# Means packed per run of edges and expanded by one-hot matmuls, with the gate computed one edge stage later

## The edit

The first layer's weights are folded together in the preparation (`W1` by `W2` plus one), so that the running sums need only a turn. In the first edge stage the scatter by GpSimd goes: one-hot matrices made by VectorE pick the last edge of each run, six matmuls pack the picked rows densely (130 columns: the mean, the first edge, the node's number), ScalarE copies them out, and the SP queue stores them in two ordered halves to a row that is read from a register. The first node stage loads 128 packed rows for each tile, from a start that is also read from a register, makes a one-hot matrix by the node's numbers, and expands means, first edges and the bias by matmuls. The gate's matmuls and its copy move to the third edge stage, which loads `edge_attr_32` in place of the gate; its store and load go. The node tables are kept in the order of the tiles, the indices are rearranged on the chip, and the last node stage stores `out` by rows of 512 bytes. The store of zeros for the means goes; the preparation gains the search for the starts.

```diff
-            act.dma_start(scratch["mean"].rearrange("(p r) d -> p (r d)", p=P).rearrange("p (s c) -> p s c", s=S),
-                         zero[:, :].unsqueeze(1).broadcast_to([P, S, TILES * MEAN_COLS])).then_inc(zeroed, 16)
...
+            for n, part, placed in ((idx_all, idx_part, idx_placed), (keys, keys_part, keys_placed)):
+                dve.tensor_scalar(placed[:, :], n[:, :], P - 1, 2, ALU.bitwise_and, ALU.logical_shift_left)
+                done(dve.tensor_scalar(part[:, :], n[:, :], 7, TILES - 1, ALU.logical_shift_right, ALU.bitwise_and))
+                done(dve.tensor_tensor(placed[:, :], placed[:, :], part[:, :], ALU.add))
+                done(dve.tensor_scalar(part[:, :], n[:, :], 9, 9, ALU.logical_shift_right, ALU.logical_shift_left))
+                done(dve.tensor_tensor(placed[:, :], placed[:, :], part[:, :], ALU.add))
+            dve.sem_inc(places_made, 1)
...
+            dve.sem_inc(search_made, 1)
+            dve.tensor_scalar(starts_tab[:, 0:TILES], runs[:, ::P], -1.0, None, ALU.add)
+            for h in range(HALVES):
+                half = slice(h * HALF, (h + 1) * HALF)
+                end = dve.tensor_scalar(place_last[:, half], runs[:, half], runs[:, h * HALF:h * HALF + 1], 1.0,
+                                        ALU.subtract, ALU.add)
+            done(end)
...
+            dve.wait_ge(near_in, TILES * 16)
+            for t in range(TILES):
+                done(dve.tensor_scalar(below[:, 0:P], near[0:S, t, 0:P], block_first[0:S, t:t + 1], None, ALU.is_lt))
+                done(dve.tensor_tensor_reduce(spare[:, 0:P], below[:, 0:P], near[0:S, t, P:2 * P], 1.0, 0.0, ALU.mult,
+                                              ALU.max, runs_ahead[:, t:t + 1]))
+            dve.tensor_copy(starts_tab[:, TILES:2 * TILES], runs_ahead[:, :])
...
         @block.sync
         def _(sp):
+            def place_half(j, u, begins, h):
+
+                if not (isinstance(j, int) and j == 0 and h == 0):
+                    sp.wait_ge(placed, (j * HALVES + h) * 16)
+                sp.dma_start(run_rows(scratch["mean_runs"], begins[2 * h], HALVES),
+                             at(packed, u)[:, HALVES * h:HALVES * h + HALVES, :]).then_inc(placed, 16)
+
...
+                j = i - 7
+                if live(j, S):
+                    begins = starts_of(nc, k, j, 0, TILES)
+                    sp.wait_ge(packed_ready, j + 1)
+                    place_half(j, u - 7, begins, 0)
...
-                j = i - 4
-                if live(j, S):
-                    pool.wait_ge(res_ready, j + 1)
-                    pool.sem_inc(pool_turn, 1)
-                    scatter(pool, scratch["mean"], at(res, u), at(row, u), size.rows - 1, at(scattered, u))
...
+                    dve.wait_ge(at(row_in, u - 2), moved(j, u - 2))
+                    if begun(j - 2):
+                        dve.wait_ge(pack_done, j - 1)
+                    for t in range(TILES):
+                        wide = P * (1 + t % HALVES)
+                        ins = dve.tensor_scalar(at(pick, u - 2)[:, t // HALVES, P * (t % HALVES):P * (t % HALVES) + wide],
+                                                k.place_row[:, 0:wide],
+                                                at(row, u - 2)[:, LAST_SLOT * TILES + t:LAST_SLOT * TILES + t + 1].bitcast(F32),
+                                                None, ALU.is_equal)
+                    ins.then_inc(pick_ready, 1)
+                if live(i, S):
...
+                if live(j, S):
+                    dve.tensor_copy(at(res, u - 2)[:, :, D:RUN_COLS].rearrange("p t n -> p n t"),
+                                    at(row, u - 2)[:, FIRST_EDGE * TILES:(DST + 1) * TILES].bitcast(F32).rearrange(
+                                        "p (n t) -> p n t", t=TILES))
                     dve.wait_ge(out_done, j + 1)
-                    dve.wait_ge(at(row_in, u - 2), moved(j, u - 2))
-                    if begun(j - 4):
-                        dve.wait_ge(at(scattered, u - 2), moved(j - 4, u - 2, TILES))
-                    dve.tensor_copy(at(res, u - 2)[:, :, D], at(row, u - 2)[:, 3 * TILES:4 * TILES].bitcast(F32))
...
+                j = i - 3
+                if live(j, S):
+                    act.wait_ge(pack_done, j + 1)
+                    if begun(j - 2):
+                        act.wait_ge(placed, (j - 1) * HALVES * 16)
+                    for b in range(HALVES):
+                        ins = act.activation(at(packed, u - 3)[:, HALVES * b:HALVES * b + HALVES, :], ps_c[b][:, :, :],
+                                             ACT.Copy)
+                    ins.then_inc(packed_ready, 1)
+                if live(i, S):
...
-                    act.activation(at(gate, u)[:, :, :], ps_g[:, :, :], ACT.Copy).then_inc(gate_ready, 1)
...
+                j = i - 3
+                if live(j, S):
+                    pe.wait_ge(res_ready, j + 1)
+                    pe.wait_ge(pick_ready, j + 1)
+                    if begun(j - 1):
+                        pe.wait_ge(packed_ready, j)
+                    for b in range(HALVES):
+                        low, high = HALVES * b, HALVES * b + 1
+                        pe.matmul(ps_c[b][:, 0, :], at(pick, u - 3)[:, b, 0:P], at(res, u - 3)[:, low, :], start=True,
+                                  stop=False)
+                        pe.matmul(ps_c[b][:, 0, :], at(pick, u - 3)[:, b, P:2 * P], at(res, u - 3)[:, high, :],
+                                  start=False, stop=True)
+                        ins = pe.matmul(ps_c[b][:, 1, :], at(pick, u - 3)[:, b, 2 * P:3 * P],
+                                        at(res, u - 3)[:, high, :], start=True, stop=True)
...
                     for t in range(TILES):
-                        ins = pe.matmul(at(ps_r, u)[:, t, :], at(run, u)[:, t * P:(t + 1) * P], k.w2_plus_one[:, :],
-                                        start=True, stop=True)
+                        ins = pe.transpose(at(ps_r, u)[:, t, :], at(run, u)[:, t * P:(t + 1) * P], k.ident[:, :])
...
-                    for t in range(TILES):
-                        ins = pe.matmul(ps_g[:, t, :], at(edge32, u)[:, t * P:(t + 1) * P], k.w_edge[:, :],
-                                        start=True, stop=True)
-                    ins.then_inc(gate_done, 1)
...
-                    if begun(i - 4):
-                        sp.wait_ge(biased_ready, i - 3)
-                    sp.dma_start(flat(at(mean, u)), rows_of(scratch["mean"], i)).then_inc(at(mean_in, u), 16)
+                    begins = starts_of(nc, k, i, TILES, TILES)
+                    if begun(i - 4):
+                        sp.wait_ge(mean_done, i - 3)
+                    for t in range(TILES):
+                        sp.dma_start(at(mean, u)[:, t, :], scratch["mean_runs"][bass.ds(begins[t], P), :]
+                                     ).then_inc(at(mean_in, u), 16)
...
+        def _(pe):
+            def body(i, u):
+                if live(i, S):
+                    pe.wait_ge(pick_ready, i + 1)
+                    if begun(i - 2):
+                        pe.wait_ge(first_edge_ready, i - 1)
+                    for t in range(TILES):
+                        ins = pe.matmul(at(ps_f, u)[:, t:t + 1], at(pick, u)[:, t, :], at(mean, u)[:, t, D:D + 1],
+                                        start=True, stop=True)
+                    ins.then_inc(first_done, 1)
+                    if begun(i - 2):
+                        pe.wait_ge(leaky_ready, i - 1)
+                    for t in range(TILES):
+                        pe.matmul(at(ps_m, u)[:, t, :], at(pick, u)[:, t, :], at(mean, u)[:, t, 0:D], start=True,
+                                  stop=False)
+                        ins = pe.matmul(at(ps_m, u)[:, t, :], k.ones32[:, :], k.b2_row[:, t, :], start=False, stop=True)
+                    ins.then_inc(mean_done, 1)
+            run_steps(pe, body, S, 0)
...
+                    dve.tensor_tensor(at(local, u)[:, :], at(mean, u)[:, :, D + 1],
+                                      k.block_at[:, bass.ds(i, 1), :].rearrange("p a t -> p (a t)"), ALU.subtract
+                                      ).then_inc(local_ready, 1)
+                    dve.wait_ge(local_ready, i + 1)
+                    if begun(i - 2):
+                        dve.wait_ge(mean_done, i - 1)
+                    dve.tensor_tensor(at(pick, u)[:, :, :],
+                                      k.place_row[:, 0:P].unsqueeze(1).broadcast_to([P, TILES, P]),
+                                      spread(at(local, u)[:, :], P), ALU.is_equal).then_inc(pick_ready, 1)
+                if live(i - 2, S):
...
-                j = i - 1
+                if live(i, S):
+                    act.wait_ge(mean_done, i + 1)
+                    if begun(i - 2):
+                        act.wait_ge(leaky_ready, i - 1)
+                    act.activation(at(sloped, u)[:, :, :], at(ps_m, u)[:, :, :], ACT.Copy, scale=SLOPE
+                                   ).then_inc(sloped_ready, 1)
...
```

(47 more changed lines are left out.)

354 lines of the change are left out of this document (223 added, 131 removed).

## The computation

```python
h = jnp.maximum(_layernorm(x), 0.0)
# layer 0: mean of messages per destination node
msg = jnp.concatenate([h[src], edge_attr_128], axis=-1) @ W1 + b1
msg_sum = jax.ops.segment_sum(msg, dst, num_segments=N)
deg = jax.ops.segment_sum(jnp.ones((dst.shape[0],), msg.dtype), dst, num_segments=N)
node_msg = msg_sum / jnp.maximum(deg, 1.0)[:, None]
out = node_msg + (node_msg @ W2 + b2)
x = x + jnp.where(out >= 0, out, RRELU_EVAL_SLOPE * out)
# layer 1: attention over the edges of a node, two batch norms, feed forward
# layer 2 (h is the normed x again)
proj_edge = (h @ W_node)[dst]
proj_radial = edge_attr_32 @ W_edge          # the gate
m_node = jax.ops.segment_sum(proj_edge * proj_radial, src, num_segments=N)
x = x + _layernorm(jnp.concatenate([h @ W_center, m_node], axis=-1) @ W_concat, ln_weight, ln_bias)
# layer 3: one matrix per relation, mean per relation and node
```

## Where the time went without the edit

| what | value |
|---|---|
| median of 3 runs | 6711.58 us |
| the profiled execution's own time, its span | 6721.36 us, 6719.6 us |
| preparation | 0 to about 130 us, VectorE busy 102.88 us |
| first edge stage | about 130 to 1143 us, GpSimd busy 766.12 us, TensorE 641.16 us |
| first node stage | about 1143 to 1665 us, DMA engines busy 0.85 |
| third edge stage | about 3920 to 4930 us, granted TensorE clock 0.85 |
| store of the zeros for the means | 25,284 KB, one issue |

### Its profile

One profiled execution on the slowest core, in us unless ns is written; L12 is line 12 of the kernel. 1 busy time (PEld: TensorE's weight loads), 2 busy tenths in 40 slices (PEclk: granted clock), 3 DMA queues, 4 the chain that ended last, 5 costly groups with the idle time before them and its releaser, 6 DMA issues. The chain is left out here.

```text
span 6719.6 us, 77949 instructions
## 1 busy us (share of the span) xinstructions
PE 3941.8 (59%) x14034; PEld 2355.2 (35%) x14034; DVE 4125.8 (61%) x11066; ACT 2268.9 (34%) x4611; POOL 4402.3 (66%) x3737
## 2 busy tenths in 40 slices
PE   1665764000577777658966667777720048788876
PEld 1444442000344444434445544444410013333332
DVE  7333333666688888674455566666659976666664
ACT  1333333333344334335556521111123332222222
POOL 2777776777677777600057756666665568888887
PEclk9678666555787788758977678888865568888888
DMA  7444444887222222195467755555546633333333
GB/s 225 117 123 123 127 131 143 267 263 247 66 55 58 62 64 65 54 401 175 153 219 232 227 139 101 104 102 101 103 117 213 213 108 43 43 43 43 43 43 37
DMA packets 767166, 872.41 MB, mean 130 GB/s; under 512 B 212895, under 2 KB 425587, under 8 KB 767105
## 3 DMA queue, kind: packets, MB, share of 16 engines
q1 hardware_dynamic: 440656, 453.86, 23.4%
q0 software_dynamic: 200704, 185.92, 15.5%
q10 hardware_dynamic: 125744, 231.99, 9.4%
HBM read 452.69 MB, written 464.35 MB: 136 GB/s over the span
## 5 line engine op out<-in xcount | busy, mean ns | idle before, releaser
L544 POOL DMA_INDIRECT at_first_table<-n_h,n_first_edge x784 | 811.7, 1035 | 825.1 <-ACT n_h L226 587.8
L552 POOL DMA_INDIRECT sum_table<-e_res,e_target x392 | 660.3, 1684 | 382.9 <-DMA sum_table<-e_res,e_target 120.7
L1961 PE MATMUL e_m<-e_by_rel,rel_w 128*128 128x512 f32 x1568 | 807.5, 675 | 0.0
L552 POOL DMA_INDIRECT out<-e_res,e_target x392 | 619.0, 1579 | 133.9 <-issue 107.5
L1090 PE MATMUL e_hs<-ident,e_hs 128*128 128x128 f32 x392 | 93.1, 381 | 827.9 <-DMA e_hs<-h_table,e_idx 827.9
L544 POOL DMA_INDIRECT att_table<-e_res,e_row x392 | 460.7, 1175 | 140.0 <-issue 139.7
L536 POOL DMA_INDIRECT e_x<-x,e_idx x392 | 378.9, 967 | 242.1 <-DMA e_idx<-idx 123.1
L536 POOL DMA_INDIRECT e_hs<-h_table,e_idx x392 | 410.2, 1046 | 131.9 <-issue 119.2
L1961 PEld LDWEIGHTS e_m<-e_by_rel,rel_w 128*128 128x128 f32 x1568 | 331.5, 217 | 425.1 <-issue 425.1
L1898 DVE SCALAR_TENSOR_TENSOR e_by_rel<-e_y,e_part_t 128x512 f32<-128x512 f32 x784 | 477.6, 681 | 0.0
L544 POOL DMA_INDIRECT mean_table<-e_res,e_row x392 | 390.3, 996 | 119.6 <-issue 108.3
(11 more groups left out here) (242 smaller groups left out, 10731.9 us busy)
## 6 DMA issues: line engine op xcount, KB each, us to landing
x_table<-n_x ACTq DMA_DIRECT2D x294, 256.0 KB, 3.2
e_hd<-at_first_table SPq DMA_DIRECT2D x196, 256.0 KB
n_x<-x_table SPq DMA_DIRECT2D x196, 256.0 KB
mean_table<-prep_zero ACTq DMA_DIRECT2D x1, 25284.0 KB
n_mean<-mean_table SPq DMA_DIRECT2D x98, 258.0 KB
e_edge<-edge128T SPq DMA_DIRECT2D x98, 256.0 KB
at_first_table<-e_zero SPq DMA_DIRECT2D x98, 256.0 KB, 2.1
gate_table<-e_gate ACTq DMA_DIRECT2D x98, 256.0 KB, 3.5
```

What stands on the lines that cost most here:

```text
L544: pool.indirect_dma_start(out=table, out_offset=bass.IndirectOffsetOnAxis(ap=idx[:, t:t + 1], axis=0), in_=tile[:, t, :], in_offset=None, ...
L552: pool.indirect_dma_start(out=table, out_offset=bass.IndirectOffsetOnAxis(ap=idx[:, t:t + 1], axis=0), in_=tile[:, t, :], in_offset=None, ...
L1961: ins = pe.matmul(flat(at(ps_m, u - 1)), k.rel_w[:, r, :], at(by_rel, u - 1)[:, r, :], start=(r == 0), stop=(r == RELS - 1))
```

## Measured

Run time went up by 4.3%.

The kernel became slower: 7003.36 us (6994.83 to 7023.68, 8 runs) against 6720.46 us (6707.39 to 6723.93, 8 runs) for the kernel before on the same chip, a ratio of 1.0428 with a 95% interval of 1.0415 to 1.0441.

What follows compares the result with a forecast made beforehand. It took a TensorE and ScalarE chain to bound the first edge stage, GpSimd's scatter the node stage, VectorE the preparation; 17 + 30 + 25 + 8 = 80 us, taken as 60, gave 6770 us, range 6650 to 6880.

Steps and rivals of the forecast that it cites:

- The first edge stage: First edge stage: without GpSimd's scatter another chain takes over and the change lengthens it; 1030 us against 1013, 17 us more.
- a chain over TensorE and ScalarE: First edge stage: turns, sums, message matmuls, ScalarE's copy, root, norm; about 8.9 us a step, 11.0 after the change.
- the packing: First edge stage: a turn (1.1 us) plus six packing matmuls instead of four, 2.85 us, replaces the W2 matmul (1.9 us).
- a rise of TensorE's clock: First edge stage: TensorE, idle for less of the step, gets more than 0.72, bringing the step to some 10.5 us.
- the way to a faster kernel: First edge stage: clock 0.85, some 9.4 us a step, 90 us less, kernel about 6670 us; faster has chance 0.3.
- The preparation: Preparation: bound by VectorE, not the store of zeros; some thirty further operations and the starts' round trip add about 25 us.
- The node stage: First node stage: held by GpSimd's scatter, which stays; smaller loads and a path over TensorE and ScalarE add 30 us.
- The gate: Third edge stage: the moved gate mostly fits into TensorE's waits, 5 to 10 us more, entered as 8.
- The sum: Whole kernel: 17 + 30 + 25 + 8 = 80 us more, taken as 60 because the chain may overlap better.

## Looking back

### Why the prediction was wrong on the node stage and the gate, and right on the first edge stage

The main cause: in the first node stage TensorE, which had done nothing there, became the engine that the stage waits for, because the expansion's matmuls over 128 rows and the bias matmuls over 1 row take turns. The stage went from 568.9 to 772.4 us, 203 of the kernel's 286 us (profiled spans of 6719.6 and 7005.6 us). With the same bias computed over 128 rows of 1/128 the kernel took 6887.66 us instead of 7003.36 and the stage 636.2 us: 136 us are that alternation, with some 20 of them perhaps from a higher granted clock that came along (0.65 after 0.50). Without the bias matmuls at all it took 6824.52 us and the stage 576.5 us: 196 us are the bias matmuls in all. The second cause is the moved gate: with it alone moved, the third edge stage took 65 us more, because loads were released beside the adds that the stage waits for.

- **The first edge stage: right in the mechanism, close in the size partly by luck.** The prediction said that GpSimd's scatter, though it set the pace, could go and save nothing, since a chain over TensorE and ScalarE lay close behind and the packing lengthens it: 17 us more. The stage took 5.3 us less (1011.7 against 1017.0). GpSimd's busy time halved from 766.12 to 372.80 us and turned into waiting. The chain was reckoned at 11.0 us a step, and a rise of TensorE's clock was to bring it to 10.5. The rise did not come: the granted clock was 0.69 after 0.72 before, and with it the way to a faster kernel, by a clock of 0.85, fell away. The pace is 900 / 89 = 10.1 us all the same (89 steps from 200 to 1100 us), after 10.3. So the chain had been priced 0.9 us a step too high; the packing, 2.6 us where 2.85 were reckoned, is 0.25 of that, and the rest stays open. The two errors, the chain and the clock, ran against each other.

- **The preparation: right.** +25 us were estimated from some thirty more operations on VectorE, which was said to bound it, and the round trip of the starts; +23.7 came. VectorE's busy time there grew from 102.88 to 122.46 us, 19.6 of the 23.7.

- **The node stage: the step that failed.** The prediction said "held by GpSimd's scatter, which stays" and priced the new work as 30 us of loads and latency. It never summed TensorE's part of a step, as it did for the first edge stage. Eight matmuls of 128 columns, four for the rows and four for the bias, and four narrow ones for the first edges stood in the diff. The profile of before had a price for them: four fp32 matmuls of this size, those by `W2` in the first edge stage, took 1.9 us a step. Eight are 3.8 us, and the four narrow ones add up to 1.9 more by the same weights: as much as 5.7 us a step, on a par with the 5.6 us at which GpSimd's scatter paced the stage before. That sum would have shown that TensorE was no longer free there, though not yet that the stage takes 7.5 us a step: each of the eight takes 0.72 us from start to start in the trace and the narrow ones 1.7 us together, 8 x 0.72 + 1.7 = 7.5 us.

- **What makes 0.72 us of it.** Packing matmuls of nearly the same size (130 columns) in the first edge stage follow one another after 0.43 us, at the same granted clock of 0.50. In the node stage every weight load that changes between 128 and 1 contracted rows stands 0.22 us after the last one, and the load of the first expansion behind the narrow matmuls, from 128 rows to 128, has no gap; with 128 rows for all of them the gaps are gone and the matmuls are at 0.43 us again.

The loads of the moved gate bear this out. The timeline of weight loads in the third edge stage of the kernel after (start, us, engine, line, operands, and the idle time before):

```profile
4613.64 1.78 PEld L1878 LDWEIGHTS e_g<-w_edge,e_edge 32*128 32x128 f32 x8 [0.22 <-issue]
4615.65 0.71 PEld L1885 LDWEIGHTS e_t<-ident,e_hd 128*128 128x128 f32 x4 [0.22 <-issue]
```

The eight loads of 32 rows have 0.22 us ahead of the first and 0.22 us behind the last, where the rows change, and none between them. So the gap belongs to the change of rows and not to a small number of them. At the higher level of the clock the same two changes leave 0.12 us (median, 4250 to 5050 us). Not every change costs: in the first edge stage of the kernel before, loads of 32 rows stand right behind one of a single row, at a granted clock of 1.00:

```profile
607.27 0.09 PEld L719 LDWEIGHTS e_k<-e_col,ones_row 1*128 1x128 bf16 x1 [1.35 <-issue]
607.27 1.08 PEld L726 LDWEIGHTS e_g<-w_edge,e_edge 32*128 32x128 f32 x8
```

The Trainium skill, TensorEngine Tiling (Array Packing), Key Properties, states: "Mode switching requires drain: Changing tiling mode (not just tile) drains the TensorE". This case's traces fit it, with 0.22 us at each change between 128 rows and 1 or 32, and no gap from 1 row to 32. That matmuls over 1 and 32 rows share a mode, other than that of 128, is an inference from these gaps; no run shows the mode itself.

- **The rest of the bias.** With the rows made equal, 636.2 - 576.5 = 60 us remain for the bias matmuls. TensorE is then busy for 304.91 of 400 us and waits for VectorE's one-hot, and a step takes 6.2 us. The four extra matmuls lengthen the way from the expansion over ScalarE's slope and norm back to the one-hot of two steps later; that this loop closes the step was worked out from the trace, not isolated by a run. Without them GpSimd's scatter goes at 5.6 us a step again, as before the change, and the loads of short rows and the one-hots, for which 30 us were estimated, cost 8.

- **The gate: wrong in what was looked at.** The prediction said that the gate "mostly fits into TensorE's waits", 5 to 10 us. With the gate alone moved, and all else as before, the kernel took 6786.69 us against 6722.19, and the third edge stage 65 us more. Its matmuls do fit: with all of them in place and the load of `edge_attr_32` held back until the message multiply, as the gate's load had been, the kernel took 6727.78 us, 1.0017 (0.9999 to 1.0036) of the one before, and the stage 6 us more. The step overlooked was the wait ahead of a load. The old one, in an in-order queue, had kept the loads of keys and rows off the last of GpSimd's four adds in a step, for whose landing the next step waits. The new one lets them run beside it, and from its issue to the next index it takes 4.2 us instead of 3.4 (medians). The kernel before, with nothing changed but the order of these loads, took 6850.46 us against 6721.2, and that time was 4.8 us. A first theory, that the gate's matmuls and copy lie on the path, had forecast the time of the gate alone rightly, and fell by the two runs that followed.

- **The sum.** 23.7 - 5.3 + 203.5 + 66.6 - 2.5 (all else) = 286 us, against 25 + 17 + 30 + 8 = 80. The node stage and the gate, forecast at 30 and 8 us, came to 203.5 and 66.6. In the changed kernel the last add takes 4.3 us to the next index, as with the gate alone moved, but holding back the load there was not tried; nor was a one-row bias matmul that does not alternate, for instance all four together.

### What to carry to other kernels

Work that a change hands to an idle engine needs a sum of its own per step, against the pace of the stage, before it is called free; here TensorE went from nothing to 7.5 us a step against a pace of 5.6. A bias by a matmul over one row of ones costs more than its columns when it takes turns with matmuls over 128 rows: the constant 1/128 over 128 rows gave 136 us of the stage back, and 116 us of the kernel. Before a load is replaced in an in-order queue, ask what its wait was holding back, and whether the new wait lets the loads behind it run beside a transfer whose landing the next step waits for.

### What was not expected of the hardware

- A change between 128 and 1 or 32 contracted rows of consecutive fp32 matmuls left 0.22 us between their weight loads at the lower level of the clock, in either direction, and 0.12 us at the higher (128 and 32 rows); with 128 and 1 rows in turn the matmuls were 0.72 us from start to start instead of 0.43. From 1 row (bf16) to 32 there was no gap.
- TensorE's granted clock stayed at 0.50, the lower of its two levels (1.2 GHz of 2.4), through the whole node stage, although the profile has it idle for only 1.2 us in 600. The profile models the ends of matmuls, and the weight loads, with their gaps, were busy for 454.32 of these 600 us. With equal rows the mean granted clock was 0.65 from 1250 to 1650 us, with TensorE busy for 304.91 of these 400 us. So the stage with the fuller record was the one at the lower level; why is not known.
- Two loads of 256 KB, issued beside the last of a step's four accumulating indirect transfers instead of just after it had landed, drew its time from issue to the next index from a median of 3.4 us to 4.2 us, or 4.8 us with both issued right around it (at 4489.94 and 4490.46 us for an add at 4490.36). The DMA engines were busy for about half of the time in that stage (0.55, 0.48 and 0.50 for the kernel before, with the gate alone moved and with the loads reordered), so a low mean share does not say that a transfer lands undisturbed.
